# Gated delta-rule attention with experts behind it: decay factors made ahead of the loop, an earlier seed transpose, another order of PSUM banks, and merge masks moved between engines

## The edit

- The factors for all chunks are made in the table part: GpSimd makes a mask `SPAN` once, TensorE multiplies it by `G` in 32 products of 512 columns, ScalarE takes the exponential, and 16 stores write 8 MB to DRAM. In the loop three loads per chunk, with pieces of 128 bytes, fetch `EX` a chunk ahead; the two products, the two exponentials and GpSimd's masked decays of each trip are gone.
- The transpose of the seed goes from slot 13 to slot 12.
- The banks of the projected tiles follow a list `PBANK`. The two tiles of a trip whose bank was used two tiles before are now 19 and 53.
- In the two merge stages of the inversion the mask now goes onto `U`, by three GpSimd products of 32 rows per level (`UM`). ScalarE then copies the stage's result out of PSUM at the head of the slot, where VectorE multiplied it by the mask before.

```diff
...
+PBANK, CLOSE = [0, 1], (19, 53)
+for _m in range(2, TILES):
+    PBANK.append(PBANK[_m - 2] if _m in CLOSE else 3 - PBANK[_m - 1] - PBANK[_m - 2])
+assert len({PBANK[-2], PBANK[-1], PBANK[0]}) == 3 and PBANK[1] not in (PBANK[-1], PBANK[0])
 STAGES = ["W0", "H", "H1", "H2", "W1", "H", "H1", "H2"]
...
     first = -((j // 2 == own // 2) & (j < own)).astype(np.float32)
-    merge = [((j // b != own // b) & (j // (4 * b) == own // (4 * b)) & (own < j)).astype(np.float32) for b in (2, 8)]
+    merge = [((j // b != own // b) & (j // (4 * b) == own // (4 * b)) & (j < own)).astype(np.float32) for b in (2, 8)]
     unit = (j == own).astype(np.float32)
...
         xf = x.rearrange("b t d -> (b t) d")
+        exd = nc.dram_tensor("exd", (NCH * NHEAD, CT * CT), F32, kind="Internal").ap()
...
             Z2 = psb("Z2", [P, NCH, NHEAD])
+            SPAN = psb("SPAN", [P, CT, CT])
+            EXS = psb("EXS", [P, 2, CT * CT])
+            NEX = NCH * NHEAD // P
             PXT = pctx.enter_context(nc.psum_tensor("PXT", [P, 2, 512], F32))
...
             xl_in = sems("xl_in", 2)
+            ex_out = sems("ex_out", 2)
+            span_sb = sem("span_sb")
             xlt_ps, xlt_sb, raw_ps, raw_sb, aw_sb, bt_sb = (sem(n) for n in (
...
                             sp.dma_start(XL[:, b], xf[bass.ds((2 * t + b) * 512, 512)].rearrange("(q p) d -> p q d", p=P)).then_inc(xl_in[b], 16)
+                    for w in range(NEX):
+                        sp.wait_ge(tab_sb, 4 * NPC + 2 * w + 2)
+                        sp.dma_start(exd[P * w:P * w + P], EXS[:, w % 2]).then_inc(ex_out[w % 2], 16)
+                    for b in range(2):
+                        sp.wait_ge(ex_out[b], 16 * ((NEX + 1 - b) // 2))
...
                     pool.memset(mhalf[:, :], -0.5).then_inc(wz, 1)
+                    pool.wait_ge(w_in, 16 * NW)
+                    pool.wait_ge(wz, 4)
+                    pool.tensor_tensor(SPAN[R:P], over(C[R:P, C_AFTER + R:C_AFTER + P], [CT, CT, CT], 2),
+                                       over(upto[:, R:P], [CT, CT, CT], 1), ALU.mult).then_inc(span_sb, 1)
...
                         pe.matmul(PTB[:, k % 2, 0:PIECE], perm, piece, start=True, stop=True).then_inc(tab_ps, 1)
+                    pe.wait_ge(span_sb, 1)
+                    for w in range(NEX):
+                        for f in range(2):
+                            k = 4 * NPC + 2 * w + f
+                            pe.wait_ge(tab_sb, k - 1)
+                            pe.matmul(PTB[:, f], flat(G)[R:P, P * w:P * w + P],
+                                      SPAN[R:P, CT // 2 * f:CT // 2 * f + CT // 2].rearrange("p a b -> p (a b)"), start=True, stop=True).then_inc(tab_ps, 1)
...
                         act.activation(flat(BETA)[:, PIECE * (k - 3 * NPC):PIECE * (k - 3 * NPC) + PIECE], PTB[:, k % 2, 0:PIECE], ACT.Copy).then_inc(tab_sb, 1)
+                    for w in range(NEX):
+                        need(act, ex_out[w % 2], 16 * (w // 2))
+                        for f in range(2):
+                            act.wait_ge(tab_ps, 4 * NPC + 2 * w + f + 1)
+                            act.activation(EXS[:, w % 2, 512 * f:512 * f + 512], PTB[:, f], ACT.Exp).then_inc(tab_sb, 1)
...
         KDS = sb("KDS", [P, NHEAD])
-        GM = sb("GM", [P, CPS, NHEAD, CT])
-        EX = sb("EX", [R, CPS, NHEAD, CT])
+        EX = sb("EX", [R, 2, NHEAD, CT])
         E2 = sb("E2", [R, NHEAD, CT])
...
         WB = sb("WB", [R, NHEAD, BK])
+        UM = sb("UM", [R, 2, NHEAD, BK])
         T0 = sb("T0", [R, NHEAD, BK])
...
         quad = PB[:, :].rearrange("p (h c) -> p h c", h=4)
-        ptile = lambda m: PP[:, m % 3, 0:HALO + P]
+        ptile = lambda m: PP[:, PBANK[m], 0:HALO + P]
         row_bank = lambda l, h: (PA, PK)[l][0:R, h % LH]
...
+        e_in = sems("e_in")
         ready, begun = sem("ready"), sem("begun")
-        qse_sb = sem("qse_sb")
+        qse_sb, um0_sb, um1_sb = sem("qse_sb"), sem("um0_sb"), sem("um1_sb")
         xr_in, xres_in, x1_out = sems("xr_in"), sems("xres_in"), sems("x1_out")
...
             "xt_ps", "xt_sb", "proj_ps", "tap0_sb", "taps_sb", "kqv_sb"))
-        gm_sb, d_ps, e_sb, kr_ps, ssr_sb, sse_sb, r2_sb, rt_sb, s1_sb, kds_sb, e2_sb, em_sb, kd_sb, kk_ps, u_sb = (
-            sem(n) for n in ("gm_sb", "d_ps", "e_sb", "kr_ps", "ssr_sb", "sse_sb", "r2_sb", "rt_sb", "s1_sb", "kds_sb",
+        kr_ps, ssr_sb, sse_sb, r2_sb, rt_sb, s1_sb, kds_sb, e2_sb, em_sb, kd_sb, kk_ps, u_sb = (
+            sem(n) for n in ("kr_ps", "ssr_sb", "sse_sb", "r2_sb", "rt_sb", "s1_sb", "kds_sb",
                              "e2_sb", "em_sb", "kd_sb", "kk_ps", "u_sb"))
...
                 def program(i, half, c):
+                    w = 4 * i + c - 3
+                    if known(w, 0, NCH):
+                        need(sp, e2_sb, 2 * (w - 1))
+                        rows_of = exd[bass.ds(w * NHEAD, NHEAD)] if not isinstance(w, int) else exd[w * NHEAD:(w + 1) * NHEAD]
+                        for s in range(NHH):
+                            sp.dma_start(EX[s:R:NHH, (c + 1) % 2], rows_of.rearrange("h (j t) -> j h t", j=CT)).then_inc(e_in[(c + 1) % 2], 16)
                     if c == 0 and known(i + 1, 1, NSC):
...
                         pe.wait_ge(xt_sb, 2 * i + 2)
-                    need(pe, taps_sb, 3 * (T - 1) if m < 2 else 3 * (T - 2))
+                    need(pe, taps_sb, 3 * (T - 1) if m in CLOSE else 3 * (T - 2))
                     w = {"q": WQ[:, h], "k": WK[:, hh * NHEAD + h], "v": WV[:, hh * NHEAD + h]}[kind]
...
                     if k == 0:
+                        need(pe, inv_sb, STEPS * w)
+                        pe.wait_ge(um0_sb, NBK * (w + 1))
                         pe.wait_ge(x1t_sb, w + 1)
                     elif k == 4:
+                        pe.wait_ge(um1_sb, NBK * (w + 1))
                         pe.wait_ge(x2t_sb, w + 1)
...
                             if STAGES[k][0] == "W":
-                                mm = pe.matmul(inv[r, h], U[r, par, h, r], XB[r, h], start=True, stop=True)
+                                mm = pe.matmul(inv[r, h], UM[r, k // 4, h], XB[r, h], start=True, stop=True)
                             else:
...
                     pe.wait_ge(kqv_sb, TILES * i - (LH if l == 0 and c == 0 else 0))
-                    if l == 0 and c == 0:
-                        pe.wait_ge(e_sb, 2 * i)
                     need(pe, u_sb, 2 * prep - 1 + l)
...
                             project(i, half, SLOTS * c + k)
-                        if k == 0 and c == 0 and do_prep:
-                            side_bank_free(i, c, run, do_run)
-                            pe.wait_ge(gm_sb, prep + CPS)
-                            pe.matmul(PB[0:R, :], after, GM[R:P, 0:2], start=True, stop=True).then_inc(d_ps, 1)
-                            need(pe, s_sb, 2 * run - 1)
-                            need(pe, u_sb, 2 * prep - 1)
-                            need(pe, vp_sb, 2 * prep)
-                            pe.matmul(PK[0:R, 0:LH], after, GM[R:P, 2:4], start=True, stop=True).then_inc(d_ps, 1)
                         if k in (1, 4) and do_run:
...
                             pe.wait_ge(x3t_sb, run + 1)
-                            if do_prep and c == 0:
-                                pe.wait_ge(e_sb, 2 * i)
-                            else:
-                                side_bank_free(i, c, run, do_run)
+                            side_bank_free(i, c, run, do_run)
                             mid, hi = slice(BK, 2 * BK), slice(2 * BK, R)
...
                                     pe.wait_ge(join_sb, 3 * run + 3)
-                                else:
-                                    need(pe, e_sb, 2 * i)
                                 if known(i - 2, 0, NSC):
...
                     for k in range(SLOTS):
+                        if do_inv and k in INV_AT and INV_AT[k] in (0, 4):
+                            act.wait_ge(inv_ps, STEPS * invn + INV_AT[k] + 1)
+                            act.activation(WB[:, :, :], inv, ACT.Copy).then_inc(inv_sb, 1)
                         if known(i, 0, NSC):
...
                             act.activation(CY[:, m % RING], ptile(m)[:, 0:P], ACT.Copy, scale=taps_of(m)[:, 0:1]).then_inc(tap0_sb, 1)
-                        if k == 0 and c == 0 and do_prep:
-                            need(act, e2_sb, 2 * prep)
-                            flat = lambda t: t.rearrange("p c h t -> p (c h t)")
-                            act.wait_ge(d_ps, 2 * i - 1)
-                            act.activation(flat(EX[:, 0:2]), PB[0:R, :], ACT.Exp).then_inc(e_sb, 1)
-                            act.wait_ge(d_ps, 2 * i)
-                            act.activation(flat(EX[:, 2:4]), PK[0:R, 0:LH].rearrange("p h c -> p (h c)"), ACT.Exp).then_inc(e_sb, 1)
                         if k in (1, 3) and do_prep:
...
                     base, _, to = stage_bufs(k)
-                    if STAGES[k][0] == "W":
```

(32 more changed lines are left out.)

## The program it belongs to

```python
beta = 2.0 * jax.nn.sigmoid(x @ Wb)
g = -jnp.exp(A_log) * jax.nn.softplus(x @ Wa + dt_bias)
def step(S, inp):
    qt, kt, vt, bt, gt = inp
    S = S * jnp.exp(gt)[..., None, None]
    for i in range(nh):
        ki, vi, bi = (kt[:, :, i], vt[:, :, i], bt[:, :, i])
        kS = jnp.einsum('bhd,bhde->bhe', ki, S)
        S = S + bi[..., None, None] * (ki[..., None] * (vi - kS)[:, :, None, :])
    o = jnp.einsum('bhd,bhde->bhe', qt, S)
    return (S, o)
```

## Where the time went without the edit

| | |
|---|---|
| median of 3 runs | 8919.44 us (8914.47 to 8927.09) |
| the profiled execution | 8925.8 us, span 8924.0 us |
| mean granted clock | 0.913 |
| TensorE matmul (PE) | 7944.6 us, 89% |
| TensorE weight load (PEld) | 6671.9 us, 75% |
| VectorE (DVE) | 6744.4 us, 76% |
| ScalarE (ACT) | 5415.4 us, 61% |
| GpSimd (POOL) | 3168.8 us, 36% |
| DMA packets | 72477 |

### Its profile

One profiled execution on the slowest core, in us unless ns is written; L12 is line 12 of the kernel. 1 busy time (PEld: TensorE's weight loads), 2 busy tenths in 40 slices (PEclk: granted clock), 3 DMA queues, 4 the chain that ended last, 5 costly groups with the idle time before them and its releaser, 6 DMA issues. The chain is left out here.

```text
span 8924.0 us, 423618 instructions
## 1 busy us (share of the span) xinstructions
PE 7944.6 (89%) x156132; PEld 6671.9 (75%) x156132; DVE 6744.4 (76%) x22809; ACT 5415.4 (61%) x19287; POOL 3168.8 (36%) x5052
## 2 busy tenths in 40 slices
PE   3888989898889888989889898989898988979999
PEld 2677777777777777777777777777777777767777
DVE  5888888888888888888888888888888888733333
ACT  2666666666666666666666666666666666623333
POOL 0333334443433334443334343443334434411111
PEclk6899999999999999999999999999999999889999
DMA  1000000000000000000000000000000000010000
GB/s 44 4 5 6 6 6 6 6 5 6 5 6 6 6 6 6 6 5 6 6 6 6 6 5 6 5 6 6 6 6 6 6 6 5 5 28 8 9 10 8
DMA packets 72477, 64.75 MB, mean 7 GB/s; under 512 B 16944, under 2 KB 67392, under 8 KB 69952
## 3 DMA queue, kind: packets, MB, share of 16 engines
q1 hardware_dynamic: 70208, 35.32, 1.4%
HBM read 26.92 MB, written 8.39 MB: 4 GB/s over the span
## 5 line engine op out<-in xcount | busy, mean ns | idle before, releaser
L780 DVE SCALAR_TENSOR_TENSOR CY<-PP,CWV,CY 128x128 f32<-128x128 f32 x4608 | 1587.9, 345 | 109.0 <-DVE CY L780 6.3
L780 DVE SCALAR_TENSOR_TENSOR CY<-PP,CWK,CY 128x128 f32<-128x128 f32 x4608 | 1585.5, 344 | 77.0
L986 POOL TENSOR_TENSOR Y<-U,C 32x256 f32<-32x256 f32 x768 | 554.5, 722 | 1223.9 <-DVE UQ L861 1183.8
L478 PE MATMUL PP<-XT,WV 128*128 128x131 f32 x3072 | 781.7, 343 | 221.6 <-issue 118.3
L692 ACT ACTIVATE CY<-PP,CWK 128x128 f32<-128x128 f32 x1536 | 562.9, 366 | 543.0 <-PE PP L478 535.0
L954 POOL TENSOR_TENSOR YF<-Y,ones 32x256 f32<-32x256 f32 x768 | 551.5, 718 | 784.0 <-DVE Y L792 743.9
L495 PE MATMUL PI<-T,WB 32*32 32x32 f32 x49152 | 722.8, 192 | 120.1 <-DVE T L792 118.9
L478 PE MATMUL PP<-XT,WK 128*128 128x131 f32 x3072 | 768.8, 338 | 68.2 <-DVE CY L780 68.2
L705 ACT ACTIVATE EM<-PK 128x128 f32<-128x128 f32 x2048 | 538.6, 280 | 474.5 <-PE PK L519 474.4
L495 PEld LDWEIGHTS PI<-T,WB 32*32 32x32 f32 x49152 | 610.5, 107 | 272.2 <-issue 202.4
L692 ACT ACTIVATE CY<-PP,CWV 128x128 f32<-128x128 f32 x1536 | 560.1, 365 | 395.5 <-PE PP L478 388.4
(11 more groups left out here) (231 smaller groups left out, 19750.7 us busy)
## 6 DMA issues: line engine op xcount, KB each, us to landing
XR<-in_L_attn_x SPq DMA_DIRECT2D x65, 64.0 KB, 1.9
XL<-in_L_attn_x SPq DMA_DIRECT2D x16, 256.0 KB, 2.8
XRES<-in_L_attn_x SPq DMA_DIRECT2D x64, 64.0 KB, 1.9
x<-X SPq DMA_DIRECT2D x64, 64.0 KB, 2.0
XI<-x SPq DMA_DIRECT2D x16, 256.0 KB, 3.1
out<-OUT SPq DMA_DIRECT2D x16, 256.0 KB, 2.3
W1S<-in_L_ffn_W SPq DMA_DIRECT2D x1, 2048.0 KB
WK<-in_L_attn_Wk SPq DMA_DIRECT2D x1, 1536.0 KB, 10.2
```

The lines of the kernel that those rows point to most:

```text
L478: pe.matmul(ptile(m), w, XT[:, half], start=True, stop=True).then_inc(proj_ps, 1)
L780: dve.scalar_tensor_tensor(CY[:, m % RING], ptile(m)[:, s:s + P], taps_of(m)[:, s:s + 1], CY[:, m % RING], ALU.mult, ALU.add).then_inc(tap ...
L986: pool.tensor_tensor(Y1[r, :, :], U[r, par, :, r], over(first[r, :], [BK, NHEAD, BK], 1), ALU.mult).then_inc(seed_sb, 1)
```

## Measured

New time over old: 0.9538, so faster.

The changed kernel takes 8502.6 us (median of 4 runs, 8499.04 to 8519.48) against 8916.95 us before; the ratio is 0.9538, 95% interval 0.9522 to 0.9555. The mean granted clock of the profiled execution is 0.956 against 0.913 before.

What follows compares the result with a forecast made beforehand. TensorE together with VectorE was taken to bound the loop. Per trip 3.7 + 1 + 3 = 7.7 us, times 64 is 493 us, less 58 us ahead of the loop: net 435 us, giving 8485 us, between 8310 and 8710.

Steps and rivals of the forecast that it cites:

- The decay products: In the loop: two decay-factor products leave TensorE, saving 3.7 us of each trip over four chunks.
- 1 us of clock: Chunk beginning with the decay products: granted clock 0.83 against 0.98 in the next; part returns, estimated 1 us per trip.
- The earlier transpose: Seed's transpose a slot earlier: TensorE waited 5.8 us per trip; 3 us counted as kept, part becoming waits for taps.
- Bank order and masks: Projection banks and merge masks in the loop: nothing counted, though two 0.42 us products per chunk leave VectorE.
- The table part: Ahead of the loop: 32 new products take 58 us, in which the stores hide.
- The way to end slower: Per-chunk gather of 128 B packets late or delaying instruction fetches: GpSimd waits 3 us per chunk, 768 us, about 9250 us.

## Review

### Why the prediction was right, and where its steps were off

The forecast was 8485 us within 8310 to 8710, and the kernel takes 8502.6 us. It rightly expected the loop to shrink because two products leave TensorE and because the wait for the seed's transpose goes. Its terms are off: the decay factors were put too large (4.7 us per trip, 3.3 measured), the transpose too small (3 us, 3.4 to 5.1 measured) and for a reason that is not the main one, and of two parts that were set to zero one is not (bank order, 1.1 us). That the sum came out within 18 us is luck, as these errors cancel.

**The main cause.** The largest part of the gain is the seed's transpose, one slot earlier. With the transpose alone put back into slot 13, the changed kernel lost 3.4% (302 us, where the whole change gains 414 us); with its move to slot 12 as the only change, the kernel before gained 2.9% (252 us). And it gains mainly through TensorE's clock, not through the waiting as such. This is one wait for the transpose in the kernel before: the timeline of TensorE (start us, us, operation, idle time before), and stretches of 1 us (length, PE, PEld, DVE, ACT, POOL, granted clock).

```profile
4131.34 0.49 PE L478 MATMUL PP<-XT,WK 128*128 128x131 f32 x2 [0.32 <-DVE CY L780]
4133.90 1.07 PE L493 MATMUL PI<-XB,U 32*32 32x32 f32 x48 [2.07 <-DVE XB L795]
4134.90 0.81 PE L478 MATMUL PP<-XT,WK 128*128 128x131 f32 x2
```

```profile
4130.00:4131.00 1.00, 1.00 (x22) 0.72 (x12) 0.89 (x6) 0.37 (x1) 0.32 (x1) 1.00 0.00 0
4131.00:4132.00 1.00, 0.51 (x3) 0.30 (x2) 0.88 (x3) 0.94 (x4) 0.52 (x2) 1.00 0.00 0
4132.00:4133.00 1.00, 0.00 (x0) 0.00 (x0) 0.95 (x3) 0.90 (x4) 0.92 (x2) 1.00 0.00 0
4133.00:4134.00 1.00, 0.10 (x7) 0.13 (x10) 0.95 (x4) 0.00 (x0) 0.92 (x2) 0.72 0.00 0
4134.00:4135.00 1.00, 1.00 (x49) 0.94 (x48) 0.98 (x4) 0.00 (x0) 0.64 (x2) 0.50 0.00 0
...
4135.10:4140.10 5.00, 5.00 (x46) 4.76 (x47) 4.17 (x16) 1.97 (x11) 0.00 (x0) 0.50 0.10 27
```

TensorE waits 0.32 and then 2.07 us; while it waits the granted clock goes from 1.00 to 0.50, which is 2.4 to 1.2 GHz, and stays there for at least the next 6 us, in which TensorE is never idle. The same projection takes 0.81 us where it took 0.49 us just before. So this wait of 2 us is paid a second time by the work behind it. By the Trainium skill, "TensorE: Matmul & The Clock Gate", section "What's actually happening", the array's clock is throttled by default and activity releases it, and only two levels occur in the record of its events. The trace agrees here, with 1.00 and 0.50 as the levels and the drop beside the idle time.

Not every such wait lowers the clock. In the same trip TensorE waited 1.85 us for the transpose at 4074.6 us, and from 4075.1 to 4080.1 us the granted clock was 1.00. Of the 151 waits for the transpose over 1.2 us between 1000 and 7000 us, the trace shows a fall by 2 us after their end at the latest for 104. In the changed kernel, of the 305 waits of 0.7 to 1.7 us in that time, it does so for 42.

Counted over 400 stretches of 5 us from 3000 to 5000 us, a granted clock under 0.75 was seen in these:

| kernel | stretches of 400 under 0.75 | us per trip | TensorE busy | idle |
|---|---|---|---|---|
| before | 69 | 119.3 | 107.2 | 12.2 |
| decay factors ahead alone | 49 | 116.0 | 103.0 | 13.0 |
| transpose in slot 12 alone | 44 | 115.9 | 104.6 | 11.4 |
| the whole change | 23 | 112.0 | 100.3 | 11.8 |
| the whole change, transpose back in slot 13 | 74 | 117.1 | 104.7 | 12.5 |
| the same, with a product ahead of the wait | 29 | 113.8 | 103.0 | 10.7 |
| the whole change, banks back | 32 | 113.1 | 100.4 | 12.7 |
| the whole change, masks back | 21 | 112.6 | 100.6 | 12.0 |

Between the whole change and the same with its transpose back, idle time differs by 0.7 us per trip and busy time by 4.4 us, with the same products. The clock can carry that: it averaged 0.92 with the transpose back and 0.97 with the whole change from 1000 to 7000 us, so it was at its lower level in about 16% and 6% of the time, an estimated 18.7 and 6.7 us per trip, and work at half pace in 12 us fewer saves up to 6 us. That it does is shown by the run with the transpose back and one product of 512 columns per chunk ahead of the wait for it: 4.6 us more work per trip, the transpose as late as before, and the time fell by 2.1% (8822 to 8629 us) with the clock back from 0.915 to 0.954. The work that counts took 98.5 us per trip, against 104.7 us without the added products, and idle time fell by 1.8 us, so the larger part came back in the pace of the work. The product brought back 185 of the 302 us; the rest was lost at the same clock as the whole change has (0.954 and 0.956), to the added work and the later transpose together.

**The decay products: 3.7 us per trip, and 1 us of clock.** The first number held: the two products were busy for 3.9 us per trip. But with them alone gone the kernel gained 3.3 us per trip, not 4.7 (8768 us; 4.7 us times 64, less the 49.6 us of the table part, would have given 8927.93 - 251 = 8677 us). Busy time fell by 4.2 us, of which 3.9 us are the products, so 0.3 us is left for the clock where 1 us was counted. Idle time, at which nothing had been counted, rose by 0.9 us, as TensorE's waits at the projections went from 66.1 us (34.6 us for the taps and 31.5 us that the profile puts down to "issue") to 83.6 us in 2000. The step that failed is the clock: it was low in the chunk that begins with the products (0.83 against 0.98), and that was read as the products' doing. Stretches of 1 us just ahead of the products in the kernel before, and the timeline there, show that it had fallen before they began:

```profile
4042.00:4043.00 1.00, 0.15 (x2) 0.00 (x0) 0.86 (x3) 0.99 (x5) 0.71 (x1) 1.00 0.03 8
4043.00:4044.00 1.00, 0.00 (x0) 0.00 (x0) 0.93 (x4) 0.52 (x3) 0.84 (x3) 1.00 0.00 0
4044.00:4045.00 1.00, 0.48 (x2) 0.37 (x2) 0.96 (x4) 0.00 (x0) 0.60 (x1) 0.85 0.00 0
4045.00:4046.00 1.00, 1.00 (x2) 0.39 (x2) 1.00 (x5) 0.67 (x2) 0.00 (x0) 0.50 0.09 16
```

```profile
4044.52 0.67 PE L478 MATMUL PP<-XT,WV 128*128 128x131 f32 x2 [2.37 <-DVE CY L780]
4045.12 2.02 PE L593 MATMUL PB<-GM,C 32*96 32x512 f32 x2
```

The trip's first projection had waited 2.37 us for the taps that held its bank, and the clock fell just after it began; the products ran under the low clock. They did so in every trip: from 1000 to 7000 us each of their records (two for one product) took at least 1.04 us, where a record of the added products, with as many columns, took 0.59 us in the median at a granted clock of 0.97 (ns, least, median, most, of the first product):

```profile
L593 PE MATMUL PB<-GM,C x100: 1056/1092/1165, 1063.3 to 6909.8; 32*96 32x512 f32 x100
```

Without the decay products the granted clock of the run rose from 0.913 to 0.926, no more.

**The earlier transpose: 3 us per trip.** It gains 3.4 us in the kernel before and 5.1 us in the changed one. The forecast reasoned that 5.8 us of waiting could be saved and about half would turn into waits for the taps. That step is off: most of it turned into those. In the changed kernel the move to slot 12 removes 110.3 us of waiting ahead of the first inversion stage in 2000, 6.5 us per trip, and the waits for the taps rise from 55.2 to 148.7 us, 5.1 us per trip. By waiting alone the move would be worth 0.7 us per trip. The other 4.4 us are busy time, and most of it is the clock's, which the term left out. The waits that came instead are more and shorter, 141 of 1.1 us on average against 60 of 1.8 us ahead of the first inversion stage, and the clock is low less often: in 23 of the 400 stretches, against 74.

**Bank order and masks: nothing.** The bank order gains 0.63% (56 us): with the old order put back a trip was 1.1 us longer, 1.0 us of it idle time of TensorE. The wait of 2.37 us ahead of the decay products, after which the clock fell, is of the kind that the new order takes away: with it the first projection of a trip did not wait in the trip that begins at 4081.4 us.

```profile
4081.46 0.49 PE L516 MATMUL PP<-XT,WV 128*128 128x131 f32 x2
```

Near the start of nearly every second trip TensorE still waits 2.4 to 3.5 us at a projection.

The masks gain 0.25% in the medians, with overlapping intervals, so no gain is shown; VectorE's two products per chunk cost little, since TensorE waited for the taps just as long with them (148.4 against 148.7 us in 2000). The two parts depend on the place of the transpose: with it in slot 13 and the decay factors ahead, the kernel with new banks and masks takes 8822 us and the one with old ones 8768 us, so there they cost 54 us. Why is open; the clock, 0.915 against 0.926, goes the same way.

**The table part: 58 us.** The loop starts 49.6 us later. The 32 products follow each other without pause at 1.6 us each, where 1.8 us was taken from a row of only two; the term was 8 us too large. They ran at a mean granted clock of 0.53 (154 to 202 us).

**The way to end slower: late loads of 128 byte pieces.** It was that the loads of 128 byte pieces come late and GpSimd waits for the factors in every chunk, 3 us each time. It did not happen. The loads' times on the page (KB each, median us to landing):

```profile
EX<-exd SPq DMA_DIRECT2D x768, 32.0 KB, 2.2
exd<-EXS SPq DMA_DIRECT2D x16, 512.0 KB, 2.6
```

GpSimd's product that reads `EX` never waited for a load from 3000 to 5000 us: the loads were issued most of a chunk of 28 us ahead and took 2.2 us. At 32 KB per load and a chunk of time the rate was not what mattered. The Trainium skill, "DMA: Bandwidth & Descriptors", section "Specifications", names 512 bytes as the least transfer for the full rate. No run here compares rates by size of piece.

### What to carry to other kernels

Where TensorE is near full, look at its granted clock in steps of a few microseconds, and price a wait that comes at one place in every pass with the slower products behind it: here 0.7 us of idle time saved per trip came with 5.1 us of time. Waiting that was spread over many short waits cost far less than about the same waiting in pieces of 2 us, so moving the producer of a regular 2 us wait forward, or putting even useless products into it, can pay although the total of the waits hardly changes. And when a low clock stands beside a piece of work, look at what the engine did before it fell, not only at the work that runs under it. And give each part of a change a run of its own: a sum that comes out can be made of errors that cancel.

### What was not expected of the hardware

After one wait of 2.07 us, with 0.32 us of idle time before it, the granted clock had halved, and it stayed at 0.50 for 6 us of uninterrupted products. A product that nobody reads, of about 1.1 us per chunk, made the kernel 185 us faster than the same kernel without it. That this is because TensorE is kept busy is not the whole story: in the table part 48 us of products without a pause, on 32 rows where the added product has 128, ran at a mean granted clock of 0.53. What makes the difference is not shown.
